# Convolution over edges: four load slots and four PSUM banks, loads three spans ahead, result added to x on TensorE

## The diff under test

The features and harmonics get four slots of their own (the ring moves to where they lay), and a span's sums four banks. A load is asked for when its slot's visit, four spans before, has been drained; the harmonics are asked for ahead of the wait for the gather. ScalarE copies the sums of span i - 3 behind the load of span i, and the weighted result of the block before behind the load of span 3. The weight products come in two halves, behind the visits of spans 2 and 3; x is added in `ps_o` by a product with the identity, and `ps_o` is copied to x. The in-degree products come in four parts behind spans 4 to 7; the row sums are 128x400, one a span. VectorE makes the one-hot in one operation instead of two.

```diff
-        ring = sb("ring", [P, 2, UN, D], F32)
-        rel = sb("rel", [P, 2, UN], F32)
...
+        feat = [sb(f"feat{s}", [P, UN, D], F32) for s in SLOTS]
+        sh = [sb(f"sh{s}", [P, UN, NSH], F32) for s in SLOTS]
...
+        ps = [ctx.enter_context(nc.psum_tensor(f"conv_ps{s}", [P, CW, NSH], F32)) for s in SLOTS]
...
-                run(v.tensor_scalar(rel[:, q, :], m.ends[:, bass.ds(t, UN), 0], base[:, 0:1], None, ALU.subtract))
-                run(v.tensor_tensor(hot[q][:, :, :], lane[:, :].unsqueeze(1).to_broadcast([P, UN, CW]),
-                                    rel[:, q, :].unsqueeze(2).to_broadcast([P, UN, CW]), ALU.is_equal))
-                take(dve, s_in[q], 32)
+                dve.drain()
+                run(v.scalar_tensor_tensor(hot[q], lane[:, :].unsqueeze(1).to_broadcast([P, UN, CW]),
+                                           base[:, 0:1], m.ends[:, bass.ds(t, UN), 0].unsqueeze(2).to_broadcast([P, UN, CW]),
+                                           ALU.add, ALU.is_equal))
+                take(dve, s_in[s], 32)
+                take(dve, s_free[q])
...
             dve.wait_ge(s_done, 1)
-            v.tensor_tensor(m.x[:, :, :], m.x[:, :, :], conv[:, :, :], ALU.add)
...
                 last.then_inc(s_free[q], 1)
+                pe.drain().then_inc(s_slot[s], 1)
...
+                take(pe, s_read)
+                nc.tensor.matmul(ps[i % 4][:, :, :].rearrange("p n k -> p (n k)"), none[:, :],
                                  m.adjT[:, 0, 0:CW * NSH], start=True, stop=True, skip_group_check=True)
                 with pe.Fori(lo, hi, UN):
-                    visit(i % 2)
-                pe.drain().then_inc(s_full[i % 2], 1)
+                    visit(i % 2, i % 4)
+                pe.sem_inc(s_full, 1)
...
+            def weights(b, side):
+
+                if side == 0:
+                    take(pe, s_agg)
+                    nc.tensor.matmul(ps_o[:, :], m.ones[:, :], b1[:, :], start=True, stop=False, skip_group_check=True)
+                    nc.tensor.matmul(ps_o[:, :], m.ident[:, :], m.x[:, bass.ds(b, 1), :].squeeze(1), start=False, stop=False,
+                                     skip_group_check=True)
+                for k in range(SIDE):
+                    last = nc.tensor.matmul(ps_o[:, :], agg[side][:, k, :], w4[:, side * SIDE + k, :], start=False,
+                                            stop=side == 1 and k == SIDE - 1, skip_group_check=True)
+                if side == 1:
+                    last.then_inc(s_o, 1)
...
             with pe.Fori(1, NB) as b:
-                incoming(b)
-                window(b, 0)
-                weights()
-                for i in range(1, PER):
+                for i in range(PER):
                     window(b, i)
-            weights()
+                    if i in (2, 3):
+                        weights(b - 1, i - 2)
+                    if i >= 4:
+                        incoming(b, i - 4)
...
                 with act.Fori(lo, hi, UN) as t:
-                    take(act, s_free[q])
+                    take(act, s_slot[s])
+                    act.dma_start(sh[s][:, :, :].rearrange("p t k -> p (t k)"),
+                                  a.sh[:, bass.ds(t * NSH, UN * NSH)]).then_inc(s_in[s], 16)
                     act.wait_ge(s_ready, act.snap(t + UN, min_val=UN, max_val=T))
...
+            def span(b, i, first):
+                load(b, i)
+                if i < AHEAD and not first:
+                    sums(PER - AHEAD + i)
+                    if i == AHEAD - 1:
+                        act.drain().then_inc(s_agg, 1)
+                if i == AHEAD:
+                    if not first:
+                        received(b - 1)
+                        weighted(b - 1)
+                if i >= AHEAD:
+                    sums(i - AHEAD)
+                outgoing(b, i)
+
+            AHEAD = 3
```

More of the change, by code:

```diff
@@ L839, in convolution_phase @@
         QS = range(2)
+        SLOTS = range(4)
+        OUT = NP // PER
         w4 = sb("w4", [P, NSH, D], F32)
@@ L843, in convolution_phase @@
         src = m.hw[:, :, :].rearrange("p h c -> p (h c)")[:, 0:T].bitcast(I32)
-        ring = sb("ring", [P, 2, UN, D], F32)
-        rel = sb("rel", [P, 2, UN], F32)
         base = sb("base", [P, 1], F32)
         none = sb("none", [P, P], BF16)
-        outs = sb("outs", [P, NB, 4], F32)
+        outs = sb("outs", [P, NB, PER], F32)
         spread = [w[:, 0:UN * CW * NSH].rearrange("p (j n k) -> p j n k", n=CW, k=NSH) for w in (m.room, m.wide)]
@@ L851, in convolution_phase @@
         agg = [w[:, UN * CW * NSH:UN * CW * NSH + SIDE * P].rearrange("p (k n) -> p k n", n=P) for w in (m.room, m.wide)]
[L852 to L859, removed]
+        RING = UN * CW * NSH + SIDE * P
+        ring = [w[:, RING:RING + UN * D].rearrange("p (j c) -> p j c", c=D) for w in (m.room, m.wide)]
+        feat = [sb(f"feat{s}", [P, UN, D], F32) for s in SLOTS]
+        sh = [sb(f"sh{s}", [P, UN, NSH], F32) for s in SLOTS]
+        junk = ctx.enter_context(nc.psum_tensor("conv_junk", [P, OUT], F32))
+        hots = ctx.enter_context(nc.psum_tensor("conv_hot", [P, 2, UN, CW], F32))
+        hot = [hots[:, q, :, :] for q in QS]
+        ps = [ctx.enter_context(nc.psum_tensor(f"conv_ps{s}", [P, CW, NSH], F32)) for s in SLOTS]
         ps_o = ctx.enter_context(nc.psum_tensor("conv_ps_o", [P, D], F32))
@@ L864, in convolution_phase @@
         s_stored = sem("s_stored")
-        s_row, s_ring, s_in, s_free, s_spread, s_full, s_read = (
-            [sem(f"{n}{i}") for i in QS] for n in ("s_row", "s_ring", "s_in", "s_free", "s_spread", "s_full", "s_read"))
+        s_row, s_ring, s_free, s_spread = (
+            [sem(f"{n}{i}") for i in QS] for n in ("s_row", "s_ring", "s_free", "s_spread"))
+        s_in, s_slot = ([sem(f"{n}{i}") for i in SLOTS] for n in ("s_in", "s_slot"))
+        s_full, s_read = sem("s_full"), sem("s_read")
         s_step, s_agg, s_o, s_done = m.s_step, sem("s_agg"), sem("s_o"), sem("s_done")
@@ L894, in _ @@
                     sp.dma_start(a.feats[:, bass.ds(g * (2 * UN * D) + q * UN * D, UN * D)],
-                                 ring[:, q, :, :].rearrange("p t k -> p (t k)")).then_inc(s_stored, 16)
+                                 ring[q].rearrange("p t k -> p (t k)")).then_inc(s_stored, 16)
                     take(sp, s_stored, 16)
@@ L909, in _ @@
                 for j in range(UN):
-                    pool.indirect_dma_start(ring[:, q, j, :], None, a.h,
+                    pool.indirect_dma_start(ring[q][:, j, :], None, a.h,
                                             bass.IndirectOffsetOnAxis(src[:, g * UN + j:g * UN + j + 1], 0)).then_inc(s_row[q], 16)
@@ L919, in run, with expand @@
                 take(dve, s_step)
-            def expand(q, t):
-                run(v.tensor_scalar(rel[:, q, :], m.ends[:, bass.ds(t, UN), 0], base[:, 0:1], None, ALU.subtract))
-                run(v.tensor_tensor(hot[q][:, :, :], lane[:, :].unsqueeze(1).to_broadcast([P, UN, CW]),
-                                    rel[:, q, :].unsqueeze(2).to_broadcast([P, UN, CW]), ALU.is_equal))
-                take(dve, s_in[q], 32)
-                v.tensor_tensor(spread[q], hot[q][:, :, :].unsqueeze(3).to_broadcast([P, UN, CW, NSH]),
-                                sh[q].unsqueeze(2).to_broadcast([P, UN, CW, NSH]), ALU.mult).then_inc(s_spread[q], 1)
+            def expand(q, s, t):
+                dve.drain()
[4 more added lines that the diff above has]
+                take(dve, s_free[q])
+                v.tensor_tensor(spread[q], hot[q].unsqueeze(3).to_broadcast([P, UN, CW, NSH]),
+                                sh[s][:, :, :].unsqueeze(2).to_broadcast([P, UN, CW, NSH]), ALU.mult).then_inc(s_spread[q], 1)
             run(v.tensor_copy(src[:, :], m.ends[:, :, 1]))
@@ L939, in _ @@
                     with dve.Fori(lo, hi, UN) as t:
-                        expand(i % 2, t)
+                        expand(i % 2, i % 4, t)
                     run(v.tensor_scalar(base[:, :], base[:, :], float(CW), None, ALU.add))
             dve.wait_ge(s_done, 1)
-            v.tensor_tensor(m.x[:, :, :], m.x[:, :, :], conv[:, :, :], ALU.add)
             v.tensor_reduce(m.outdeg[:, :], outs[:, :, :], X, ALU.add)
@@ L947, in _, with visit @@
         def _(pe):
-            def visit(q):
+            def visit(q, s):
                 take(pe, s_spread[q])
@@ L952, in visit @@
                     k = j % COLS * D
-                    last = nc.tensor.matmul(ps[q][k:k + D, :, :].rearrange("p n k -> p (n k)"), feat[q][:, j, :],
+                    last = nc.tensor.matmul(ps[s][k:k + D, :, :].rearrange("p n k -> p (n k)"), feat[s][:, j, :],
                                             spread[q][:, j, :, :].rearrange("p n k -> p (n k)"),
@@ L956, in visit @@
                 last.then_inc(s_free[q], 1)
+                pe.drain().then_inc(s_slot[s], 1)
             def window(b, i):
                 lo, hi = bounds(pe, b, i)
-                take(pe, s_read[i % 2])
```

(78 more changed lines are left out.)

## The program it belongs to

```python
h = jnp.maximum(_layernorm(x, axis=-1), 0.0)
Y = real_sh_l3(edge_vectors)                                   # edges x 16
msg = h[sources][:, :, None] * Y[:, None, :]                   # edges x 32 x 16
agg = jax.ops.segment_sum(msg, targets, num_segments=n_atoms)  # nodes x 32 x 16
x = x + agg.reshape(n_atoms, -1) @ W + b
```

## The kernel as it stood

| | |
|---|---|
| profiled execution, its own time / span | 4113.28 us / 4111.3 us |
| first gather of the convolution starts / last one starts | 1332.16 / 2322.74 us |
| first visit of TensorE starts | 1348.98 us |
| addition of `conv` to x (line 943) starts | 2510.24 us |
| TensorE granted clock in each 100 us from 1330 to 2530 | 0.50 |
| a copy of 128x800 of `adjT` on ScalarE (line 1005) | 847 ns |

### One profiled run, no edit

How to read it: one execution, slowest core, us unless ns; L and a number is a source line. 1 busy time by engine, 2 the same in 40 slices (tenths; PEclk the granted TensorE clock), 3 DMA queues, 4 the chain that set the end, 5 groups by cost and what they waited for, 6 DMA issues and landing times. The chain is left out here.

```text
span 4111.3 us, 66536 instructions
## 1 busy us (share of the span) xinstructions
PE 2698.4 (66%) x14225; PEld 1637.4 (40%) x14276; DVE 1932.7 (47%) x4646; ACT 814.2 (20%) x2248; POOL 2345.7 (57%) x2609
## 2 busy tenths in 40 slices
PE   0057777768886466666666666999856666666667
PEld 0012222235554233333333333666545454454544
DVE  7889999955555444444444443222222222222221
ACT  2001111136654111111111111000012121222221
POOL 0046777666600777777777403762067777777770
PEclk9589999977777555555555556999855555555555
DMA  8011111101000222222222210100022222222221
GB/s 321 0 29 23 23 23 23 23 21 24 23 1 7 55 55 54 57 58 54 55 56 58 47 28 21 24 23 8 0 41 40 40 41 40 40 40 40 40 40 10
DMA packets 310321, 165.23 MB, mean 40 GB/s; under 512 B 198686, under 2 KB 291150, under 8 KB 310062
## 3 DMA queue, kind: packets, MB, share of 16 engines
q1 hardware_dynamic: 176462, 77.09, 7.3%
q0 software_dynamic: 76224, 53.32, 6.4%
q10 hardware_dynamic: 57600, 34.43, 3.3%
HBM read 105.11 MB, written 58.29 MB: 40 GB/s over the span
## 5 line engine op out<-in xcount | busy, mean ns | idle before, releaser
L1330 POOL DMA_INDIRECT edge_half<-half_rows,edge_idx x814 | 769.8, 946 | 255.2 <-issue 236.0
L910 POOL DMA_INDIRECT conv_ring<-features,hw x784 | 742.1, 947 | 249.6 <-issue 245.3
L541 PE MATMUL adja_ps<-adja_hot_key,adja_hot_low 128*128 128x512 bf16 (+1 forms) x1950 | 444.0, 347 | 294.1 <-PEq L77 252.9
L1416 PE MATMUL edge_ps_s<-edge_hid,edge_hot 128*128 128x64 f32 x1628 | 391.8, 420 | 276.5 <-PEq L77 276.5
L487 POOL DMA_INDIRECT sorted_edges<-adja_pay,adja_place x416 | 419.9, 1009 | 185.4 <-issue 99.4
L1416 PEld LDWEIGHTS edge_ps_s<-edge_hid,edge_hot 128*128 128x128 f32 x1628 | 372.3, 329 | 370.5 <-issue 361.6
L531 DVE TENSOR_SCALAR adja_hot_key<-room 128x800 bf16<-128x800 int16 x1000 | 491.7, 492 | 0.0
L541 PEld LDWEIGHTS adja_ps<-adja_hot_key,adja_hot_low 128*128 128x128 bf16 x2000 | 162.7, 100 | 575.1 <-issue 523.6
L1145 PE MATMUL prop_ps<-adjT,wide 128*96 128x512 bf16 (+1 forms) x1750 | 352.1, 358 | 38.3 <-PEq L77 38.3
L1371 DVE TENSOR_TENSOR edge_pre<-edge_ps_h,edge_half 128x256 f32<-128x256 f32 (+1 forms) x222 | 89.1, 401 | 605.0 <-DMA edge_half<-half_rows,edge_idx 504.1
L927 DVE TENSOR_TENSOR room<-conv_hot,room 128x1792 f32<-128x1792 f32 x100 | 202.5, 2025 | 209.6 <-DVEq L77 209.3
(11 more groups left out here) (292 smaller groups left out, 3680.2 us busy)
## 6 DMA issues: line engine op xcount, KB each, us to landing
sorted_edges<-setu_blank SPq DMA_DIRECT2D x44, 527.0 KB, 11.1
edge_half<-half_rows,edge_idx POOLq DMA_INDIRECT x814, 2.4
conv_ring<-features,hw POOLq DMA_INDIRECT x784
source_rows<-conv_ring SPq DMA_DIRECT2D x112, 112.0 KB
room<-source_rows ACTq DMA_DIRECT2D x100, 112.0 KB
wide<-source_rows ACTq DMA_DIRECT2D x100, 112.0 KB
edge_pay<-sorted_edges SPq DMA_DIRECT2D x150, 68.0 KB, 2.0
adja_pay<-pay_in SPq DMA_DIRECT2D x104, 68.0 KB
```

Source lines behind the costliest of these rows:

```text
L541: last = nc.tensor.matmul(ps[i][:, c:c + n], hot_low[:, j, :], hot_key[:, j, c:c + n], start=first, stop=True, skip_group_check=True)
L910: pool.indirect_dma_start(ring[:, q, j, :], None, a.h, bass.IndirectOffsetOnAxis(src[:, g * UN + j:g * UN + j + 1], 0)).then_inc(s_row[q], 16)
L1330: pool.indirect_dma_start(half[:, j, :], None, a.half, bass.IndirectOffsetOnAxis(idx[:, j:j + 1], 0)).then_inc(s_half[q], 16)
L1416: last = nc.tensor.matmul(ps_s[:, :], hot[:, j, :], hid[:, j, :], start=first and j == 0, stop=True, skip_group_check=True)
```

## A guess before measuring

A chain through four engines, not the gather or one engine, was taken as the bound. TensorE's terms summed to 44.4 us a block against 46.2; 24 blocks gave 43 us, the ends 8, hence 4004 us, range 3945 to 4040.

## Timing with the edit

Slower: a run takes 1.0% more time than it did.

The changed kernel is slower: 4130.6 us (median of 17 runs, 4090.54 to 4153.53) beside 4093.53 us for the kernel before (17 runs, 4048.53 to 4102.12), a ratio of 1.0102 with a 95% interval of 1.0070 to 1.0133.

What follows compares the result with a forecast made beforehand.

Steps and rivals of the forecast that it cites:

- That the refill stays: Once a block, ScalarE still asks for span 4's load behind the weighted result's copy; TensorE's wait stays, 7.4 us.
- One reading behind it: In the kernel before, the next visit was read as coming at 1691.54, 6.5 us after the weight products end.
- The forecast's second reason: The sums' bank that span 4 wants is read only after the weighted result's copy; no separate size given.
- The span on TensorE: A bare span on TensorE takes 1.93 + 1.03 + 0.37 and a little for the new drain, 3.5 us.
- The other terms: TensorE's block: four spans with in-degree parts 17.2 us, two bare 7.0, span 2 7.0, span 3 5.8.
- The separate addition at the end and smoother loads in the first block: At the convolution's end and in its first block, these give some 8 us more gain.
- The way to the other side: Drains and split in-degree pieces each cost TensorE half a microsecond more: block 47 us, about 4072 us; slower by over 1% 0.06.
- VectorE's step "shortened by one operation": VectorE's step per span, with one operation fewer, stays under TensorE's; no size given.
- If the refill were hidden after all, the gather's 39.7 us would bound a block: With TensorE's once-a-block wait gone, the gather sets the block at 39.7 us and the time near 3920 us.
- the 51 us that were forecast as the whole gain: Some 24 shorter blocks give 43 us; the separate addition at the end and smoother first-block loads some 8 more.

## Looking back

### Why the prediction was wrong

The forecast was 4004 us, 1.3% under the 4054.96 us that three runs of the kernel before had given, in a range of 3945 to 4040 us; the kernel got 1.0% slower (4130.6 beside 4093.5 us over 17 runs each, ratio 1.0102). Of the 127 us between forecast and measurement 39 come from the kernel before, which over more runs was slower than the forecast's base; the wrong sign does not. Which wait would stay was seen, and its price was right; the sum failed on another term.

**The main cause.** The kernel is slower because each visit's loop on TensorE now holds a drain (`pe.drain()`, whose increment frees the load slot), where one drain stood behind the loop. In this place it costs 0.35 us more in each of 200 spans, 2.8 us a block, and a block grew by 1.69 us (47.91 from 46.22): without it the change would have gained. With the drain put back behind the loop, and ScalarE's wait for a free slot out of its loop with it, a block took 45.1 us and the ratio was 0.9923.

Why the change had no more to gain is the second cause. It is meant to have loads three spans ahead, and within a block they are. But once in every block ScalarE, which asks for the loads, waits for the weighted result of the block before ahead of asking for span 4: it stood idle for 19.46 us, and from the end of the weight products to the next visit TensorE lost 7.5 us. Before the change this stretch was 6.5 us long and held a visit, so that TensorE's idle time in it grew from 4.1 to 7.1 us. The wait that the buffers should have removed was kept and got longer. With only ScalarE's order changed, so that it asks for the loads of spans 4 and 5 ahead of that wait, the 7.5 us became 1.25, a block 41.5 instead of 47.9 us, and the ratio 0.9717.

**That the refill stays: right.** The forecast put the time from the end of the weight products to the visit of span 4 (the refill) at 7.4 us, 6.5 as before and 0.9 for a copy that now stands ahead of the asking; the trace has 7.5. One reading behind it was wrong: in the kernel before, the visit 6.5 us behind the products was not the next one, as the forecast had it, but the second, behind one at 1685.14. The length of the stretch does not depend on this, but what TensorE loses in it does. The forecast's second reason, that the bank of span 4 is read only behind the copy, weighed little: with the loads asked for earlier the bank was still read there, and the stretch fell to 1.25 us. The Trainium skill tells where a wait like ScalarE's is spent (DMA: Bandwidth & Descriptors, section "Anatomy of one DMA — SWDGE (gpsimd) path", written for transfers that GpSimd asks for): the DMA engines do not wait on semaphores, any such wait is spent on the issuing engine's sequencer before the transfer is dispatched. The trace agrees: a free slot and a gather far ahead did not bring span 4's features before ScalarE had come to the line, at 1683.42, 2.8 us behind the copy.

**The span on TensorE: the step that failed.** The sum put a bare span on TensorE (a clear and a visit) at "1.93 + 1.03 + 0.37 and a little for the new drain, 3.5 us" and built the block from it. It measured 3.8: the idle time ahead of the clear is 1.53 us and not 1.03 and a little (0.17). The other terms are off in the same direction: the four spans with in-degree parts 19.0 us from 1640.13 to 1659.18 and not 17.2; two bare ones 7.6 and not 7.0; span 2 with half of the weight products 7.4 and not 7.0; span 3 with the other half 6.2 and not 5.8. Together with the refill 47.8 and not 44.4 us. The drain is some 2.8 of these 3.4: with it behind the loop the same terms measured 17.6, 7.0, 7.1 and 5.8 us, and the refill 7.6. So the term that was mis-sized is the drain inside the loop, taken at 0.17 us a span and costing 0.35 by its place alone; without it only the in-degree spans (0.4 us) and the refill (0.2) lie over the forecast by more than 0.1 us, and what makes these longer is open.

**"The separate addition at the end and smoother loads in the first block", 8 us: hardly there.** Outside the 22 middle blocks the convolution took 166.3 us, 162.7 before. Three blocks at 1.69 us more would add 5.1, so some 1.5 us were gained at the ends, an estimate from these lengths.

**The way to the other side: half right.** The forecast named it (the drain in every visit and the four in-degree parts half a microsecond each, a block of 47 us, slower) and gave slower by over 1% a chance of 6%. Its 47 us do not follow from that price: eight drains alone would make 44.4 + 4 = 48.4 us, and with the parts 50.4. The drain is enough for the slowdown: without it inside the loop the kernel was 0.8% faster than before, not 1.0% slower. The parts are not part of it: they cost some 0.1 us together, and with the 25 products in one piece the block took 48.5 us, longer by 0.6, because bare spans then wait for VectorE.

**VectorE's step "shortened by one operation": hardly.** Before, the one-hot's two operations and their gaps gave steps of 4.14 us (visits at 1645.35 and 1649.49); after, VectorE's spread operations follow at 4.03 us (1685.73 and 1689.75): the one operation takes 343 ns where the two took 254 and 283, but the gaps ahead of it and of the spread grew from 1.13 and 0.26 to 1.23 and 0.37 us. That the drain now ahead of the operation makes them longer is likely and not shown. Nor does VectorE's step stay under TensorE's everywhere, as the forecast had it: bare spans on TensorE are 3.8 us. It mattered little, since TensorE was slower in six of eight spans and VectorE had run ahead.

**"If the refill were hidden after all, the gather's 39.7 us would bound a block", near 3920 us: the wrong limit.** With the refill hidden a block took 41.5 us, set by TensorE. Against their bases the times do not part the two: 3920 to 4054.96 us is 0.967, and the four runs gave 0.9717 (0.9634 to 0.9799). Only with the drain moved as well did visits in the middle of the convolution wait for the gather; a block then took 40.5 us, and the kernel 3963 us.

### What to carry to other kernels

More buffers bring loads forward only as far as the engine that asks for them gets in its own program: follow that engine line by line and look for a wait, even one in a block, that stands ahead of an asking it has no need to hold back. In a loop whose engine sets the pace, price a new drain or handshake from a trace, per turn, before counting on time elsewhere; here 0.35 us times 200 spans, 70 us, was more than the 51 us that were forecast as the whole gain. And when a late copy has to hold back the work on an accumulator, let it hold back only that, and put the askings ahead of it.

### What the runs showed of the hardware

A TensorE drain inside the loop body, with one turn of the loop in each span, cost 0.35 us a turn over the same drain behind the loop's end, in spans that go on to a clear (1.53 against 1.18 us of idle time), to the in-degree products (0.77 against 0.42) and to the weight products (0.63 against 0.28) alike. Why a drain costs more there is not shown by these runs. The granted clock of TensorE was 0.50 of full speed, its lower level of 1.2 GHz, in all the stretches of the convolution that were looked at before and after the change, so no difference here is one of clock.
